# Layer 0 attention of a four-layer model: loads in two queues and one block, value products among the first ropes, the last unit's reciprocals read from PSUM

**Trace summary.** The page is one execution under the profiler, slowest core; times in us unless marked ns, Lnnn a source line. Parts: engine busy times, 40 slices in busy tenths (PEclk is TensorE's granted clock), DMA queues, the critical chain, the costliest instruction groups (busy, mean ns, idle before and its releaser), DMA issues. The chain is left out here.

```text
span 2262.2 us, 30540 instructions
## 1 busy us (share of the span) xinstructions
PE 1779.3 (79%) x9076; PEld 873.2 (39%) x9090; DVE 1562.8 (69%) x3641; ACT 1009.5 (45%) x1979; POOL 805.7 (36%) x691
## 2 busy tenths in 40 slices
PE   3999999982747996599979748987667888749996
PEld 1444444431522334223354322335312233437774
DVE  3655555534467863599936757863668999779998
ACT  1444454441423670258921014660355666235552
POOL 3666777742031221300010131220016666434443
PEclk8899999995877996789979877996867999759998
DMA  3233333321032100511000051100010000010000
GB/s 110 74 81 81 81 81 81 81 46 33 1 98 69 45 23 14 173 34 43 25 2 1 0 163 30 44 23 5 17 44 12 0 0 0 25 71 0 0 0 19
DMA packets 117259, 97.91 MB, mean 43 GB/s; under 512 B 50866, under 2 KB 95412, under 8 KB 116500
## 3 DMA queue, kind: packets, MB, share of 16 engines
q1 hardware_dynamic: 117140, 96.44, 14.9%
HBM read 45.14 MB, written 20.32 MB: 29 GB/s over the span
## 5 line engine op out<-in xcount | busy, mean ns | idle before, releaser
L2229 ACT ACTIVATE l0a_core_probs<-bank 128x512 f32<-128x512 f32 x256 | 152.3, 597 | 181.4 <-PE bank L2139 178.9
L2052 DVE TENSOR_REDUCE l0a_core_rowmax<-bank 128x1 f32<-128x512 f32 x256 | 168.0, 684 | 93.3 <-PE bank L2030 93.0
L538 PE MATMUL bank<-stg_k_st,stg_q_st 48*128 48x512 bf16 (+3 forms) x768 | 172.3, 349 | 53.0 <-PEq L266 48.0
L1503 POOL TENSOR_TENSOR l3scan_hc<-l3scan_state,l3scan_c_sb 128x512 f32<-128x512 f32 x128 | 162.2, 1270 | 82.1 <-DVE l3scan_state L1485 72.9
L554 PE MATMUL bank<-stg_q_st,stg_k_st 64*128 64x512 bf16 (+3 forms) x768 | 166.5, 335 | 25.1 <-ACT l1a_core_probs L610 8.0
L1443 PE MATMUL bank<-l3scan_hc,ident 128*128 128x512 f32 x256 | 153.1, 689 | 30.1 <-DVE l3m_zs L1495 21.0
L591 DVE TENSOR_REDUCE l1f_core_rowmax<-bank 128x1 f32<-128x512 f32 x256 | 154.3, 670 | 9.8 <-PE bank L538 9.8
L610 ACT ACTIVATE l1f_core_probs<-bank 128x512 f32<-128x512 f32 x256 | 137.9, 602 | 44.2 <-PE bank L554 41.1
L1485 DVE TENSOR_TENSOR_SCAN l3scan_state<-l3scan_decay,bank 128x512 f32<-128x512 f32 x128 | 154.1, 1209 | 1.5 <-ACT l3scan_decay L1465 1.5
L2030 PE MATMUL bank<-l0a_core_k_hi,l0a_core_q_split 128*128 128x512 f32 x256 | 138.7, 550 | 17.1 <-DVE l0a_core_q_t L2049 15.7
L1765 POOL TENSOR_TENSOR l3e_hid_lo<-l3e_hid,l3e_hid_hi 128x512 fp32r<-128x512 f32 x72 | 100.9, 1401 | 136.4 <-DVE l3e_hid_hi L1756 136.4
(11 more groups left out here) (498 smaller groups left out, 4128.4 us busy)
## 6 DMA issues: line engine op xcount, KB each, us to landing
l0a_core_q_t<-l0a_core_q_t SPq DMA_DIRECT2D x64, 128.0 KB, 2.0
l0a_core_q_max<-l0a_core_q_split SPq DMA_DIRECT2D x64, 128.0 KB, 2.3
l0a_core_inv<-l0a_core_inv_scr SPq DMA_DIRECT2D x64, 128.0 KB
l3g_w<-in_l3f_w SPq DMA_DIRECT2D x18, 256.0 KB, 5.8
l0a_core_k_t<-l0a_core_k_t SPq DMA_DIRECT2D x32, 128.0 KB, 2.0
l0a_core_k_lo<-l0a_core_k_rest SPq DMA_DIRECT2D x32, 128.0 KB, 2.3
stg_q_st<-l1a_q_scr SPq DMA_DIRECT2D x32, 96.0 KB, 2.5
stg_k_st<-l1a_k_scr SPq DMA_DIRECT2D x32, 96.0 KB, 2.5
```

Of the source, the lines that this page charges most:

```text
L538: nc.tensor.matmul(bank_of["m", n][:, 0:keys_to(qt)], q_st[g][half(r), j, qt * P:(qt + 1) * P], k_st[g][half(r), j, 0:keys_to(qt)], start= ...
L1503: nc.gpsimd.tensor_tensor(hc[n % HC_RING][:, :], state[n % RING][:, :], c_sb[n % RING][:, :], ALU.mult).then_inc(hc_done, 1)
L2052: ins = nc.vector.tensor_reduce(rowmax[p % 2][:, s:s + 1], src[:, :], AX.X, ALU.max)
L2229: nc.scalar.activation(probs[p % 2][:, kt, h, :], e_bank[(p + s + (s >= SUM_AT)) % 2][:, :], ACT.Exp, scale=scale).then_inc(exp_done, 1)
```

**Starting point.**

| | before |
|---|---|
| median of three runs | 2263.65 us |
| the profiled execution, its own time | 2263.89 us |
| its span in the profile | 2262.2 us |
| first rope projection on TensorE starts | 30.29 us |
| first score product on TensorE starts | 66.07 us |
| last copy of the attention's output (`yT`) starts | 526.09 us |
| next block's first norm step starts | 528.11 us |
| TensorE busy, share of the span | 79% |
| VectorE busy | 69% |
| ScalarE busy | 45% |
| GpSimd busy | 36% |

**Computes.**

```python
def _layernorm(x, axis=-1, eps=1e-05):
    m = jnp.mean(x, axis=axis, keepdims=True)
    v = jnp.var(x, axis=axis, keepdims=True)
    return (x - m) / jnp.sqrt(v + eps)

def _L0_attn_ref(x, Wq, Wk, Wv, Wo):          # x is (4, 512, 128)
    H, KV, DH = (16, 4, 64)
    def _rotate_half(t):
        t1, t2 = (t[..., :DH // 2], t[..., DH // 2:])
        return jnp.concatenate([-t2, t1], axis=-1)
    B, L, D = x.shape
    G = H // KV
    q = (x @ Wq).reshape(B, L, H, DH)
    k = (x @ Wk).reshape(B, L, KV, DH)
    v = (x @ Wv).reshape(B, L, KV, DH)
...
    q = q * cos + _rotate_half(q) * sin
    k = k * cos + _rotate_half(k) * sin
    qg = q.reshape(B, L, KV, G, DH)
    attn = jnp.einsum('bqkgd,bskd->bkgqs', qg, k) * DH ** (-0.5)
    attn = jax.nn.softmax(attn, axis=-1)
    out = jnp.einsum('bkgqs,bskd->bqkgd', attn, v).reshape(B, L, H * DH)
    return out @ Wo
...
x = _layernorm(x + _L0_attn_ref(x, L0_attn_Wq, L0_attn_Wk, L0_attn_Wv, L0_attn_Wo), axis=-1)
x = _layernorm(x + _L0_ffn_ref(...), axis=-1)
...
```

**Change tried.**

`load_state` no longer runs a block of its own: the load of x goes to the end of the first block of the attention and is waited for only at the end of that attention, and the load of the identity joins the weights. The loads are issued by two engines, SyncE and ScalarE, in one block that waits for none of them. They count on two semaphores: `rope_loaded` for what the first four units' ropes of batch entry 0 need, `rest_loaded` for all others but x. The queries' and keys' weights are loaded and rearranged in two halves. The value products and their copies move into the attention's main block, four pairs of tiles behind the first three projections and four behind the first unit's maxima, in the banks of the scores. The order of the prologue's uses changes, and SyncE's order with it. The -1 rows of `k_lo` are set by GpSimd at the start of the main block. For the last unit the sums are made by TensorE over 64 rows each, with the two parts added in PSUM, and VectorE takes the reciprocal from PSUM in two halves, one ahead of and one behind the multiplication of the unit before.

```diff
@@ -92,16 +92,8 @@
 def load_state(env):
-    nc = env.nc
-    with Stage(env, "init") as st:
-        loaded = st.sem("loaded")
-        with nc.Block() as block:
-            @block.sync
-            def _(sp):
-                sp.dma_start(env.x[:, :, :], env.dram["x"]).then_inc(loaded, 16)
-                sp.dma_start(env.xT[:, :], env.dram["xT"]).then_inc(loaded, 16)
-                sp.dma_start(env.ident[:, :], env.dram["ident"]).then_inc(loaded, 16)
-                sp.wait_ge(loaded, 48)
+    env.x_load = (env.x[:, :, :], env.dram["x"])
+    env.ident_load = (env.ident[:, :], env.dram["ident"])
...
-            ones = sc.sb("ones", [P, SUM_TILE])
+            ones = sc.sb("ones", [P, A_DH])
...
-            loads = [(wq_halves[:, :], dram["l0a_wq"]), (wk_halves[:, :, :], dram["l0a_wk"])]
-            for i in range(P // SWAP):
-                rows = slice(A_DH * (i // 2) + i % 2, A_DH * (i // 2 + 1), 2)
-                loads += [(cos[rows, :], dram["l0a_cos"][SWAP * i:SWAP * (i + 1), :]),
-                          (sin[rows, :], dram["l0a_sin"][SWAP * (i ^ 1):SWAP * (i ^ 1) + SWAP, :])]
-            loads += [(wv[:, :], dram["l0a_wv"]), (wo[:, :, :], dram["l0a_wo"])]
+            early_q, early_kv = MIDDLE * P, MIDDLE // PAIRS_PER_KV
+            rope_loads = [(env.xT[:, 0:SEQ], dram["xT"][:, 0:SEQ]), (wq_halves[:, 0:early_q], dram["l0a_wq"][:, 0:early_q]),
+                          (wk_halves[:, 0:early_kv, :], dram["l0a_wk"][:, 0:early_kv, :])]
+            rope_loads += [(cos[i:P:2, :], dram["l0a_cos"][A_DH * i:A_DH * (i + 1), :]) for i in range(2)]
+            sin_loads = [(sin[slice(A_DH * (i // 2) + i % 2, A_DH * (i // 2 + 1), 2), :], dram["l0a_sin"][SWAP * (i ^ 1):SWAP * (i ^ 1) + SWAP, :])
+                         for i in range(P // SWAP)]
+            rest_loads = [(wq_halves[:, early_q:], dram["l0a_wq"][:, early_q:]), (wk_halves[:, early_kv:, :], dram["l0a_wk"][:, early_kv:, :]),
+                          (env.xT[:, SEQ:], dram["xT"][:, SEQ:])]
+            v_loads = [(wv[:, :], dram["l0a_wv"]), env.ident_load, (wo[:, :, :], dram["l0a_wo"])]
...
-                    for dst, src in loads:
-                        sp.dma_start(dst, src).then_inc(loaded, 16)
-
-                @block.tensor
-                def _(pe):
-                    pe.wait_ge(loaded, 16 * len(loads))
-                    for n in range(TILES // 2):
-                        if n >= 2:
...
+                    for dst, src in rope_loads:
+                        sp.dma_start(dst, src).then_inc(rope_loaded, 16)
+                    for dst, src in rest_loads:
+                        sp.dma_start(dst, src).then_inc(rest_loaded, 16)
+                    sp.dma_start(*env.x_load).then_inc(x_loaded, 16)
...
+                    for dst, src in sin_loads:
+                        act.dma_start(dst, src).then_inc(rope_loaded, 16)
+                    for dst, src in v_loads:
+                        act.dma_start(dst, src).then_inc(rest_loaded, 16)
...
-                    dve.wait_ge(loaded, 16 * len(loads))
                     for j in range(A_KV):
                         for h in range(2):
-                            nc.vector.memset(k_lo[j][rest[h], h, :].bitcast(F32), 0.0).then_inc(is_set, 1)
-                    dve.wait_ge(is_set, 2 * A_KV)
-                    for j in range(A_KV):
-                        for h in range(2):
-                            nc.vector.memset(k_lo[j][m_row[h], h, :].bitcast(F32), -1.0)
+                            nc.vector.memset(k_lo[j][rest[h], h, :].bitcast(F32), 0.0)
                 @block.gpsimd
                 def _(pool):
@@ -1958,6 +1937,23 @@
                         for h in range(2):
...
+            def arrange(dve, heads, kvs):
+                nc.vector.tensor_copy(wq[:, heads].rearrange("p (h j two) -> p h j two", two=2, j=SWAP),
+                                      wq_halves[:, heads].rearrange("p (h two j) -> p h j two", two=2, j=SWAP))
+                nc.vector.tensor_copy(wk[:, kvs, :].rearrange("p k (h j two) -> p (k h) j two", two=2, j=SWAP),
+                                      wk_halves[:, kvs, :].rearrange("p k (h two j) -> p (k h) j two", two=2, j=SWAP)).then_inc(arranged, 1)
+
+            def pe_values(pe, n):
+                if n >= 2:
+                    pe.wait_ge(v_kept, n - 1)
+                for t in range(2):
+                    mm = nc.tensor.matmul(e_bank[n % 2][:, 256 * t:256 * (t + 1)], env.xT[:, (2 * n + t) * P:(2 * n + t + 1) * P],
+                                          wv[:, :], start=True, stop=True)
+                mm.then_inc(v_ready, 1)
...
+            def act_values(act, n):
+                act.wait_ge(v_ready, n + 1)
+                nc.scalar.copy(v_all[:, 2 * n:2 * n + 2, :].rearrange("p t n -> p (t n)"), e_bank[n % 2][:, :]).then_inc(v_kept, 1)
...
-            before = [(w, (0, p), 0) for p in range(Q_SLOTS) for w in "qk" if w == "q" or keyed((0, p))]
-            before += [("m", (0, 0), s) for s in range(A_STEPS)] + [("turn", (0, 0), 0)] + [("m", (0, 1), s) for s in range(A_STEPS)]
+            before = [("q", (0, 0), 0), ("k", (0, 0), 0), ("q", (0, 1), 0)]
+            before += [("m", (0, 0), s) for s in range(A_STEPS)] + [("turn", (0, 0), 0), ("q", (0, 2), 0), ("k", (0, 2), 0)]
+            before += [("m", (0, 1), s) for s in range(A_STEPS)] + [("q", (0, 3), 0)]
...
+            ROPES, VALUES_FIRST = 3, 4
...
-                    for p in range(Q_SLOTS):
-                        listed = [(n, use) for n, use in numbered_before if use[1] == (0, p)]
-                        for what in "qk" if keyed((0, p)) else "q":
-                            sp_swap(sp, (0, p), listed, what)
-                        if p < 3:
-                            sp_place_high(sp, (0, p))
-                        if keyed((0, p)):
-                            sp_place_keys(sp, (0, p))
+                    sp_swap(sp, (0, 0), uses_of(0), "q")
+                    sp_swap(sp, (0, 0), uses_of(0), "k")
+                    sp_place_high(sp, (0, 0))
+                    sp_swap(sp, (0, 1), uses_of(1), "q")
+                    sp_place_keys(sp, (0, 0))
+                    sp_place_high(sp, (0, 1))
+                    sp_maxima(sp, use_of(numbered_before, "turn", 0), (0, 0))
+                    sp_swap(sp, (0, 2), uses_of(2), "q")
+                    sp_swap(sp, (0, 2), uses_of(2), "k")
+                    sp.wait_ge(v_kept, TILES // 2)
                     sp_values(sp, (0, 0))
+                    sp_place_high(sp, (0, 2))
+                    sp_swap(sp, (0, 3), uses_of(3), "q")
+                    sp_place_keys(sp, (0, 2))
                     sp_values(sp, (0, 2))
-                    sp_maxima(sp, use_of(numbered_before, "turn", 0), (0, 0))
                     run(sp, sp_unit)
                     sp_spread(sp, at(*END, -1))
-                    sp_pack(sp, END)
-                    sp_fetch(sp, END)
-                    sp_store(sp, END)
-                    sp_spread(sp, END)
+                    sp.wait_ge(x_loaded, 16)
                 @block.tensor
                 def _(pe):
-                    for n, use in numbered_before:
+                    pe.wait_ge(rope_loaded, 16 * (len(rope_loads) + len(sin_loads)))
+                    pe.wait_ge(arranged, 1)
+                    for n, use in numbered_before[:ROPES]:
                         pe_use(pe, n, use)
+                    pe.wait_ge(rest_loaded, 16 * (len(rest_loads) + len(v_loads)))
+                    for n in range(VALUES_FIRST):
+                        pe_values(pe, n)
+                    for n, use in numbered_before[ROPES:ROPES + A_STEPS]:
+                        pe_use(pe, n, use)
+                    for n in range(VALUES_FIRST, TILES // 2):
+                        pe_values(pe, n)
+                    for n, use in numbered_before[ROPES + A_STEPS:]:
+                        pe_use(pe, n, use)
+                    pe.wait_ge(v_kept, TILES // 2)
+                    pe.wait_ge(arranged, 2)
+                    pe.wait_ge(is_set, 2 * A_KV)
                     run(pe, pe_unit)
                     pe_v(pe, END, TPS - 2)
                     pe_v(pe, END, TPS - 1)
+                    pe.wait_ge(summed, number(END) + 1)
+                    for src, start in ((total[1], True), (probs[1][:, TPS - 1], False)):
+                        for h in range(2):
+                            mm = nc.tensor.matmul(e_bank[SUM_AT % 2][half[h], :], ones[:, :], src[:, h, :], start=start, stop=not start)
+                    mm.then_inc(s_ready, 1)
                     pe_y(pe, at(*END, -1))
-                    pe_sum(pe, END, 0)
                     pe_y(pe, END)
                 @block.vector
                 def _(dve):
                     dve.sem_inc(taken, SHARED - 1)
-                    for n, use in numbered_before:
+                    dve.wait_ge(rope_loaded, 16 * (len(rope_loads) + len(sin_loads)))
+                    arrange(dve, slice(0, early_q), slice(0, early_kv))
```

(68 more changed lines are left out.)

1 line of the change is left out of this document (added).

**Predicted.** The prediction took both ends of layer 0's attention as latency chains, not limited by engine throughput. Net 30 us at the start plus 13 at the end gave 43 us saved: 2220.5 us, between 2211 and 2233.

**After the run.** Change in run time: -1.6%.

The changed kernel takes 2228.38 us, the median of four runs (2225.63 to 2230.78), against 2263.4 us before (2262.01 to 2267.4, four runs): a ratio of 0.9842, 95% interval 0.9823 to 0.9861, or 35 us less: faster by 1.6%, with the whole interval below 1. The profiled execution took 2230.22 us.

The account below looks back on a forecast made before the run.

Parts of the forecast that it names:

- Loads without a wait: Program start: one issue block on two queues, only the ropes' tensors awaited; first rope at about 8 us, 22 us saved.
- The chain from the first rope to the first score product: Layer 0 attention's start: 26 us instead of 35.8, only two units' ropes ahead of the first maxima; score product about 34.
- casts that queue behind value copies: Rope chain: ScalarE's first casts wait behind value copies that need all weights; a charge within the 26 us, not sized separately.
- swaps that queue behind the load of x: Rope chain: the first swaps through DMA wait behind x's load; a charge within the 26 us, not sized separately.
- The first unit gives back 2 us: First attention unit: the third unit's rope is less ready, so 2 of 32 us saved at the start are lost, net 30.
- The end, 13 us: Attention's last unit: without the DRAM round trip the last multiplication starts near 510.2 instead of 523.23, saving 13 us.
- The estimate of 1.8 us for half a reciprocal: Last unit: VectorE's half-width reciprocal of 256 elements takes about 1.8 us, by the slope of 53 ns over 8 elements.
- The units between keep their pace: Attention units between start and end: their pace stays unchanged, adding nothing to the 43 us sum.
- TensorE's clock behind: Behind the changed start: TensorE's granted clock over 450 us was the uncertainty left in the forecast.
- The way to a slower kernel: Denser start leaves TensorE at its low level some 100 us longer, costing about 50 us, ending near 2270; slower 0.02.
- a sum of 43: Whole kernel: net 30 us saved at the attention's start plus 13 us at its end.

**Why the prediction held in its direction and range, and which of its terms missed.**

**The main cause.** Most of the 35 us is latency taken out of a serial start, and the rest a round trip through DRAM taken out of the end. TensorE's busy time is 1780 us as before. By the runs, the attention's end moved from 542.9 to 505.2 us, 37.7 us, which divides so. 7.2 us are the loads' start and the seams between the blocks: with all value products put back ahead of the ropes, with the wait for all loads but x that this brings, and with the old order, the value products began at 13.16 instead of 18.78 us and the first rope came at 23.07 instead of 30.29; TensorE's pause of 1.71 us for VectorE's cleared rows, between value products and first rope, is gone too. 8.8 us are the order of the prologue: with the new order put into that kernel the attention ended at 512.5 instead of 521.3 us. 7.3 us are the move of the value products, and of the wait for the remaining loads, behind the first rope: 512.5 to 505.2. 13.1 us are the last unit's sums inverted from PSUM, measured both ways: 23.99 to 10.92 us from the last value products to the copy of the attention's output, and 24.07 us again with that alone put back. These make 36.4; the remaining 1.3 us was not traced. The shares of the first three hold for this order of putting them in, as all act on one chain: with the first load's block alone put back the attention ended 6.6 us later, at 511.8.

**Loads without a wait; predicted 22 us to the first rope: held.** It came at 8.94 us instead of 30.29, 21.35 us earlier. The largest piece is not a load: the value products that no longer stand ahead are 9.5 us of it, and the wait for the loads that the rope does not need another 4.4, since with both put back it came at 22.78. The wait that the load of the state had to itself was the larger part of what loads cost: with that block alone put back, the first rope came at 17.60. The estimate's reason, that the ropes need half of the first block's bytes, is not what set the time: 1.2 MB for the ropes took 7.0 us from the first issue to VectorE's first copy, 0.9 MB with the state's block put back took 7.3, and that block's 2.1 MB take 8.0. The second queue was the smaller part: with all loads in one queue the first rope came at 11.35. By the Trainium skill, "DMA: Bandwidth & Descriptors", section "Issuing engines are not separate DMA queues", transfers started by several engines run on the same 16 DMA engines, and starting them from two engines saves the time of the starting alone. The trace agrees: what the second queue saved was issuing, as with one queue the first rope waited for the end of SyncE's issues at 9.44 us, and with two they end at 5.63 and the rope's own transfers are the last to come, at 7.80.

**The chain from the first rope to the first score product; predicted 26 us instead of 35.8: this step failed in its size.** It took 29.53 us. The step said that the value products move into gaps of the rope chain, and took TensorE's time for them as costless there. They are not: with all of them ahead of the ropes the chain took 25.35 us, so their place in it costs 4.2 us, more than the 3.5 us by which the forecast missed. What the trace shows of this is that the maxima were done at 26.94 us and their transposition stood behind four value groups until 30.16, which is 3.1 us of the 4.2, and that the first projection took 2.05 us, where it took 1.02 when TensorE had worked before it, another 1.0. Putting all eight groups ahead of the maxima did not cure it: the maxima began 2.2 us later and the first score product came 0.3 us earlier. That the whole move pays is because the first rope comes 13.8 us earlier for it. What made the chain shorter is its order: with all value products ahead it took 35.62 us in the old order and 25.35 in the new. The prediction also charged the chain for casts that queue behind value copies and for swaps that queue behind the load of x. Neither was large: the first cast waited for GpSimd's addition, not for a value copy, and the first swap took 3.43 us from its issue to the addition instead of 2.79.

**The first unit gives back 2 us: held.** From the first score product to GpSimd's first addition of sums are 10.52 us instead of 8.38. With the old order put back they are 8.4 again.

**The end, 13 us: held.** 13.07 us. The estimate of 1.8 us for half a reciprocal, from forms of 8 and 16 elements, was measured at 1.76.

**"The units between keep their pace", and TensorE's clock behind: a miss of about 4 us.** From the second unit on the loop took 0.8 us more, and everything behind the attention, whose code is the same, took 3.5 us more. That is most likely no cost of the change: over the eight profiled executions the same code behind the attention took 1715.6 to 1731.7 us, in no order that follows the edits, and each kernel has one profiled execution. It follows the granted clock. The stretch of 5490 matmul records behind the attention, by the views of the windows, the kernel before first:

```profile
542.90:1573.40 1030.50, 788.55 (x5490) 355.58 (x5490) 694.60 (x2214) 442.80 (x1036) 175.65 (x232) 0.85 0.15 45
```

```profile
505.20:1539.50 1034.30, 791.33 (x5490) 354.75 (x5490) 692.33 (x2214) 442.89 (x1036) 175.67 (x232) 0.84 0.15 45
```

The same stretch with the end alone put back, the shortest of the eight, and with all value products between the projections and the maxima, the longest:

```profile
514.90:1542.10 1027.20, 784.99 (x5490) 353.07 (x5490) 694.00 (x2214) 443.04 (x1036) 176.09 (x231) 0.85 0.15 45
```

```profile
504.00:1547.50 1043.50, 801.17 (x5490) 357.95 (x5490) 694.88 (x2214) 443.09 (x1036) 175.65 (x231) 0.83 0.15 44
```

The columns are the stretch, its us, the busy times of TensorE, its weight loads, VectorE, ScalarE and GpSimd with their counts, the granted clock, the DMA share and GB/s. The clock reads 0.85, 0.84, 0.85 and 0.83, TensorE's busy time goes with it from 784.99 to 801.17 us, and so does the length, while the other engines' busy times stay within a few us. By the trace's record of the clock, the lower level was granted for 514 us behind the attention in the shortest of the eight and for 560 us in the longest; sorted by these times at the lower level, 514, 517, 521, 521, 534, 537, 548 and 560 us, the eight take 1715.6, 1719.4, 1719.3, 1719.9, 1722.8, 1721.7, 1725.8 and 1731.7 us. That is about 0.35 us of length for each us at the lower level. So one execution's length of this untouched part says nothing of an edit at the program's start, and 16 us of 2228, 0.7%, is what it can hide. Why the clock fell where it did was not tried.

**The way to a slower kernel, TensorE at its low level for some 100 us longer: it did not come.** In the profiled executions the lower level was granted for 568 us in the whole of the changed kernel and for 586 in the kernel before, and up to the attention's end for 34 us against 65. By the 0.35 us above, 100 us at the lower level would have cost about 35 us, an estimate, and not the 50 that the prediction gave.

The likeliest time (2220.5, measured 2228.4) rested on a sum of 43 where the spans give 34.2: the first rope came 0.9 us later than forecast, the chain took 3.5 us more, the units gave back 1.0 us more than the 2, and the part behind 3.5 us; the end was right. All four misses point the same way, and the last of them is most likely the chance of one execution's clock.

**What to carry to other kernels.**

A start in which loads, independent products and a dependent chain stand one behind another is worth its whole length: count what the first link of the chain really needs, load that first, wait for that alone, and order the chain by what the first consumer waits for. A block that issues loads without waiting still ends only with its last issue, and whatever stands behind the block waits for that. Work moved into such a chain's gaps is not free on an in-order engine: look for what stands behind it in that engine's order, here a transposition of 0.3 us that waited 3.2 us for value products. And a detour that is hidden inside a loop is to be looked at again for the last iteration, where 13 us of it lay open while two reciprocals of 1.8 us did the same work.

**What the runs showed of the hardware that was not expected.**

TensorE's first instructions run at half pace though the record of the granted clock reads 1.00 there. These are windows of the changed kernel (columns as above):

```profile
8.00:13.00 5.00, 4.06 (x5) 1.85 (x6) 2.40 (x5) 0.00 (x0) 2.79 (x5) 1.00 1.04 418
21.00:27.00 6.00, 5.74 (x11) 3.48 (x12) 4.88 (x8) 1.23 (x2) 4.41 (x5) 0.50 0.40 105
27.00:37.00 10.00, 8.46 (x27) 4.41 (x25) 5.88 (x11) 2.51 (x5) 2.24 (x3) 0.98 0.22 71
38.00:44.00 6.00, 5.35 (x12) 2.95 (x10) 3.34 (x6) 2.00 (x5) 4.23 (x5) 0.50 0.40 109
```

In the first, 8 to 13 us, the clock reads 1.00, and the first projection took 2.05 us; with 9.5 us of value products ahead of it, it took 1.02 us. With the state's block put back it took 2.04 us at 17.60, and with one queue 2.04 at 11.35: the pace follows what TensorE did before, nothing in each of the slow cases, and not the time. The lower of its two levels, 1.2 GHz, is half of 2.4 GHz. The Trainium skill, "TensorE: Matmul & The Clock Gate", section "What's actually happening", has the lower level as the default, which activity releases. The projections of 2.05 and 1.02 us agree. The 1.00 of a window ahead of the first entry in the clock's record, which begins at 13.8 us here, is therefore no evidence of the clock. Later in the chain the record and the durations do agree: 0.50 from 21 to 27 us, with the fall in TensorE's wait of 3.5 us ahead of the maxima.

A reciprocal on VectorE costs by its elements: 203 ns for 8 (in SBUF), 256 for 16 and 1760 for 256 (from PSUM), so some 6.3 ns each, against the 0.69 us of a multiplication of 512 columns. For 512 columns that is about 3.5 us, an estimate from two halves. It is cheap against a round trip that lies open. In the loop, the 436 us between the first score product and the last value products of the kernel before, VectorE was busy for 240 us and TensorE for 420:

```profile
66.07:502.10 436.03, 419.77 (x1680) 193.67 (x1680) 239.75 (x448) 212.49 (x361) 295.90 (x178) 0.99 0.29 76
```

There the round trip is hidden behind other units' work, and 32 such reciprocals would add some 110 us to VectorE, an estimate; whether that would pay was not tried.
